# Gated linear attention: the routed log decays as three bf16 parts, and a new order of three pieces of work

### Which function is being tuned?

```python
q2 = (x @ Wqa @ Wqb).reshape(B, L, H, DK) * scale
k2 = jax.nn.softmax((x @ Wka @ Wkb).reshape(B, L, H, DK), axis=-1)
gk1 = (jax.nn.log_sigmoid(x @ Wg1a @ Wg1b + bg1) / NORMALIZER).reshape(B, L, H, DK)
gk2 = (jax.nn.log_sigmoid(x @ Wg2a @ Wg2b + bg2) / NORMALIZER).reshape(B, L, H, DK)
...
gk_e = gk2[:, None] * mfac          # mfac: one-hot of the token's expert
# within chunk_gla:
g = jnp.cumsum(gc, axis=1)
qg = qc * jnp.exp(g)
kg = kc * jnp.exp(-g)
A = jnp.einsum('cthd,cshd->chts', qg, kg)
```

### What was edited?

The routed log decays are kept once (`routed`), no longer double-buffered in f32. They are cut into three bf16 parts: ScalarE copies the high part out, VectorE subtracts it, ScalarE copies the middle part, GpSimd subtracts that into the lowest. Each running sum of the routed kind is then three bf16 matmuls, added up in PSUM, in place of one f32 matmul (which the trace shows as two instructions). `Ds` becomes bf16.

The order changes too. The transposition of finished rows (`xt`) moves from behind the decay logits of step 1 to step 2, ahead of its scores. Both halves of the key logits are emptied by VectorE in step 2, and both log decays are made in step 3.

```diff
+        routed = gk[:, 0, 1]
+        high = gk[:, 1, 1].rearrange("p t c -> p (t c)").bitcast(BF16).rearrange("p (b t c) -> p b t c", b=2, t=2)
+        middle, lowest = (sb(own, "gl_" + n, [P, 2, 2, HD], BF16) for n in ("middle", "lowest"))
+        logits = lambda b, k: routed if k else gk[:, b % 2, 0]
-        Ds = sb(own, "gl_Ds", [P, 2, 2, 2, P])
+        Ds = sb(own, "gl_Ds", [P, 2, 2, 2, P], BF16)
-        between = {5: (("y", -1, 0),), 6: (("v", 1, 0),), 7: (("v", 1, 1),)}
+        between = {2: (("xt", -2, 0),), 5: (("y", -1, 0),), 6: (("v", 1, 0),), 7: (("v", 1, 1),)}
         after = {0: (("z", 1, 0), ("z", 1, 1)),
-                 1: (("z", 1, 2), ("z", 1, 3), ("xt", -2, 0)),
+                 1: (("z", 1, 2), ("z", 1, 3)),
 # TensorE
-                    if j < 2:
-                        pe.wait_ge(s_gk, ONE + 2 * b + j + 1)
+                    if j == 0:
+                        pe.wait_ge(s_gk, ONE + b + 1)
+                    if j == 1:
+                        pe.wait_ge(s_part, ONE + b + 1)
-                            mm = nc.tensor.matmul(four[:, 0:4:3] if t == 0 else four[:, 1:3], gk[:, p, kind, t, F],
-                                                  Ds[:, p, t].rearrange("p a c -> p (a c)"), start=True, stop=True)
+                            for i, part in enumerate((high, middle, lowest)):
+                                mm = nc.tensor.matmul(four[:, 0:4:3] if t == 0 else four[:, 1:3], part[:, p, t, F],
+                                                      Ds[:, p, t].rearrange("p a c -> p (a c)"), start=(i == 0), stop=(i == 2))
 # ScalarE
+                def take_high(b):
+                    act.wait_ge(s_res, ONE + b + 1)
+                    if b >= 2:
+                        act.wait_ge(s_e, ONE + NJ * (b - 1))
+                    nc.scalar.activation(high[:, b % 2], routed, ACT.Copy).then_inc(s_hi, 1)
+                def take_middle(b):
+                    act.wait_ge(s_rest, ONE + b + 1)
+                    nc.scalar.activation(middle[:, b % 2], routed, ACT.Copy).then_inc(s_mid, 1)
...
                     if j == 4 and ahead:
+                        take_high(b + 1)
                         key_exps(b + 1)
+                    if j == 5 and ahead:
+                        take_middle(b + 1)
 # VectorE
+                def rest(b):
+                    dve.wait_ge(s_hi, ONE + b + 1)
+                    nc.vector.tensor_tensor(routed, routed, high[:, b % 2], ALU.subtract).then_inc(s_rest, 1)
...
-                    if ahead and j == 3:
-                        key_logits(b + 1, 1)
                     if 0 <= J < NSTEP:
                         mask_scores(J)
...
                     if ahead and j == 2:
                         key_logits(b + 1, 0)
-                    if ahead and j in (2, 3):
-                        log_decay(b + 1, j - 2)
+                        key_logits(b + 1, 1)
                     if j == 4 and ahead:
                         same_expert(b + 1)
                         routed_mask(b + 1)
+                    if ahead and j == 3:
+                        log_decay(b + 1, 1)
+                        log_decay(b + 1, 0)
+                    if ahead and j == 4:
+                        rest(b + 1)
 # GpSimd
+                def low(b):
+                    pool.wait_ge(s_mid, ONE + b + 1)
+                    nc.gpsimd.tensor_tensor(lowest[:, b % 2], routed, middle[:, b % 2], ALU.subtract).then_inc(s_part, 1)
...
+                    if j == 5 and ahead:
+                        low(b + 1)
```

More of the change, by code:

```diff
@@ L1426, in gated_linear_attention @@
         s_zero, s_pre, s_fm, s_lp, s_low = (sem("gl_" + n) for n in ("zero", "pre", "fm", "lp", "low"))
+        s_res, s_hi, s_rest, s_mid, s_part = (sem("gl_" + n) for n in ("res", "hi", "rest", "mid", "part"))
         E_, QK, SC, PR, O_ = 0, (1, 2), (3, 4), (5, 6), 7
@@ L1628, in logs @@
                     if b >= 1:
-                        act.wait_ge(s_gk, ONE + n - 1)
+                        act.wait_ge((s_gk, s_res)[k], ONE + b)
                     flat = ab[:, k].rearrange("p t c -> p (t c)")
-                    nc.scalar.activation(flat, gk[:, b % 2, k].rearrange("p t c -> p (t c)"), ACT.Abs).then_inc(s_abs, 1)
+                    nc.scalar.activation(flat, logits(b, k).rearrange("p t c -> p (t c)"), ACT.Abs).then_inc(s_abs, 1)
                     act.wait_ge(s_abs, ONE + n + 1)
@@ L1747, in decay_logits @@
                     dve.wait_ge(s_zp, ONE + 4 * b + n + 1)
-                    nc.vector.tensor_tensor(gk[:, b % 2, k, t], ps[:, bank_of(("z", b, n))], bias[:, k], ALU.add).then_inc(s_z, 1)
+                    if n == 2:
+                        dve.wait_ge(s_part, ONE + b)
+                    nc.vector.tensor_tensor(logits(b, k)[:, t], ps[:, bank_of(("z", b, n))], bias[:, k], ALU.add).then_inc(s_z, 1)
                 def log_decay(b, k):
                     dve.wait_ge(s_ln, ONE + 2 * b + k + 1)
-                    z = gk[:, b % 2, k].rearrange("p t c -> p (t c)")
+                    z = logits(b, k).rearrange("p t c -> p (t c)")
                     nc.vector.scalar_tensor_tensor(out=z, in0=z, scalar=0.0, in1=ab[:, k].rearrange("p t c -> p (t c)"),
-                                                   op0=ALU.min, op1=ALU.subtract).then_inc(s_gk, 1)
+                                                   op0=ALU.min, op1=ALU.subtract).then_inc((s_gk, s_res)[k], 1)
+                def rest(b):
+                    dve.wait_ge(s_hi, ONE + b + 1)
+                    nc.vector.tensor_tensor(routed, routed, high[:, b % 2], ALU.subtract).then_inc(s_rest, 1)
                 def key_logits(b, t):
```

### Where does the old version spend its time?

One profiled execution on the slowest core, in us unless ns is written; L12 is line 12 of the kernel. 1 busy time (PEld: TensorE's weight loads), 2 busy tenths in 40 slices (PEclk: granted clock), 3 DMA queues, 4 the chain that ended last, 5 costly groups with the idle time before them and its releaser, 6 DMA issues. The chain is left out here.

```text
span 2146.8 us, 39395 instructions
## 1 busy us (share of the span) xinstructions
PE 1916.9 (89%) x15688; PEld 1358.4 (63%) x15701; DVE 1489.5 (69%) x2079; ACT 1222.3 (57%) x2386; POOL 843.1 (39%) x494
## 2 busy tenths in 40 slices
PE   6999999997799776899999999998599999969998
PEld 5777776453698555656666666666366666645665
DVE  4666655766899793477776777776389999964445
ACT  4333334675454475556666666664389999963222
POOL 4222223654000462023434343444588888840000
PEclk9999999998899997889999999999599999989999
DMA  2000000000000002000000000000000000014442
GB/s 75 19 19 19 19 19 3 1 1 0 2 1 1 1 1 70 13 1 2 1 1 2 2 1 1 2 2 1 1 2 2 2 2 2 2 36 109 99 96 55
DMA packets 31332, 36.91 MB, mean 17 GB/s; under 512 B 6096, under 2 KB 19568, under 8 KB 31152
## 3 DMA queue, kind: packets, MB, share of 16 engines
q1 hardware_dynamic: 31152, 34.39, 6.5%
HBM read 31.83 MB, written 2.56 MB: 16 GB/s over the span
## 5 line engine op out<-in xcount | busy, mean ns | idle before, releaser
L2175 POOL TENSOR_TENSOR b_lg<-b_lg,b_decay 128x2048 f32<-128x2048 f32 x64 | 290.7, 4543 | 52.8 <-DVE b_lg L2139 52.7
L1861 POOL TENSOR_TENSOR gl_AT<-gl_AT 128x768 f32<-128x768 f32 x64 | 130.0, 2031 | 332.9 <-DVE gl_AT L1805 332.9
L2102 ACT ACTIVATE b_lg<-b_lg,b_nm 128x256 f32<-128x256 f32 x512 | 218.5, 504 | 6.9 <-DVE b_nm L2144 6.9
L2139 DVE TENSOR_SCALAR b_lg<-ps 128x2048 f32<-128x2048 f32 x64 | 146.7, 2292 | 40.8 <-PE ps L2004 39.6
L2021 PE MATMUL ps<-eye,b_lg 128*128 128x128 f32 x1024 | 141.6, 282 | 14.7 <-ACT b_lg L2102 13.9
L2144 DVE TENSOR_REDUCE b_nm<-b_lg 128x8 f32<-128x2048 f32 x64 | 145.7, 2276 | 1.7 <-POOL b_lg L2175 1.5
L2021 PEld LDWEIGHTS ps<-eye,b_lg 128*128 128x128 f32 x1024 | 114.5, 144 | 48.2 <-ACT b_lg L2102 23.9
L163 PE MATMUL ps<-m_diag,m_g 128*128 128x128 f32 x1024 | 128.9, 287 | 17.6 <-DVE m_g L244 15.0
L244 DVE TENSOR_TENSOR_SCAN m_g<-m_du,m_a 128x1028 f32<-128x1028 f32 x64 | 140.9, 2275 | 1.4 <-PE ps L163 0.9
L163 PEld LDWEIGHTS ps<-m_diag,m_g 128*128 128x128 f32 x1024 | 123.9, 201 | 25.2 <-DVE m_g L244 12.7
L2344 ACT ACTIVATE x_a<-ps,x_b 128x512 f32<-128x512 f32 x72 | 49.6, 690 | 137.5 <-PE ps L2296 93.9
(11 more groups left out here) (381 smaller groups left out, 4823.8 us busy)
## 6 DMA issues: line engine op xcount, KB each, us to landing
x_gb<-gate_rows SPq DMA_DIRECT2D x14, 1024.0 KB, 9.9
l_w<-in_wl SPq DMA_DIRECT2D x12, 322.0 KB, 2.9
x_res<-in_x SPq DMA_DIRECT2D x8, 256.0 KB, 4.8
x_gb<-gate_rows SPq DMA_DIRECT2D x16, 128.0 KB, 3.0
out<-x_res SPq DMA_DIRECT2D x8, 256.0 KB, 2.3
x_w<-in_x_w SPq DMA_DIRECT2D x3, 576.0 KB, 5.3
l_spread<-kw_rows SPq DMA_DIRECT2D x12, 128.0 KB, 2.4
gl_bias<-in_g_bg SPq DMA_DIRECT2D x1, 512.0 KB, 5.0
```

Of the source, the lines that this page charges most:

```text
L1861: nc.gpsimd.tensor_tensor(A[:, 0], A[:, 0], A[:, 1], ALU.add).then_inc(s_sum, 1)
L2102: ins = nc.scalar.activation(lg[:, s % LG, k // 2, k % 2], lg[:, s % LG, k // 2, k % 2], ACT.Exp, bias=nm[:, s % LG, k:k + 1])
L2139: nc.vector.tensor_scalar(lg[:, s % LG].rearrange("p g t k -> p (g t k)"), ps[:, 0:4].rearrange("p g k -> p (g k)"), -CLAMP, CLAMP, ALU.ma ...
L2175: nc.gpsimd.tensor_tensor(lg[:, s % LG].rearrange("p g t k -> p g (t k)"), lg[:, s % LG].rearrange("p g t k -> p g (t k)"), decay[:].rearr ...
```

### What were the times without the change?

| | us |
|---|---|
| median of 3 runs | 2149.55 (2146.08 to 2151.76) |
| the profiled execution, its time | 2148.63 |
| its span | 2146.8 |
| TensorE busy | 1916.9 (89%) |
| VectorE busy | 1489.5 (69%) |
| ScalarE busy | 1222.3 (57%) |
| GpSimd busy | 843.1 (39%) |

### Did it help?

Slower: a run takes 0.81% more time than it did.

The changed kernel takes 2168.01 us (2160.86 to 2170.02) against 2149.55 us: a ratio of 1.0081 over all runs, 95% interval 1.006 to 1.0102 (the two medians alone give 1.0086). The forecast was 2119 us, faster. In the profiled execution the gated linear attention, from its first matmul to the next stage's first projection, grew from 623.6 us (900.3 to 1,523.9) to 640.0 us (904.1 to 1,544.1).

A forecast was written before the change was run, and what follows sets the result against it. TensorE was taken to bound the stage, busy 94.69 of 100 us. From 2149.5 us, 46 us saved (about 30 of waits, 16 of sums) and 16 given back on VectorE made 2119 us, range 2103 to 2135.

The forecast's parts named there:

- the two old waits: TensorE's waits at the mean-square matmul (18.0 us) and the transposition (10.1 us): nearly all of about 30 us should go.
- six bf16 matmuls take about 0.68 us and hide their weight loads: Routed running sums on TensorE: 0.68 us a step instead of 1.13, 98 ns weight loads hidden behind 113 ns matmuls.
- this is worth 16 us: Shorter routed running sums on TensorE: 0.25 us saved a step over 64 steps, 16 us in all.
- the last two have room: ScalarE's two added copies and GpSimd's added subtraction per batch: both engines were said to have room for them.
- The step that failed: VectorE, crowded in steps 1 to 5 of a batch, sets the pace: 1 us a batch given back, 16 us.
- The way to the other side: Unhidden weight loads cancel the sums' saving, the ScalarE-VectorE-GpSimd chain delays the factors: about 2158 us; slower given 0.04.

### Why was the prediction wrong?

The forecast was 2119 us, 30 us faster; the kernel became 18 us slower (2168.01 against 2149.55). The stage that the change touches, the gated linear attention, grew from 623.6 to 640.0 us in the profiled executions.

**The main cause.** The new order puts two log decays of VectorE back to back, and GpSimd's addition of the two kinds of scores runs between them, while the second one waits. The pair takes 3.97 us instead of 2.35, the factors that TensorE needs come 1.5 us late, TensorE stands still, and its clock then falls in most batches. With the addition held back until both log decays are done, and nothing else different from the change, the kernel took 2131.04 us: 37 us of the change's time come from this one collision by the medians, of which the profiled executions show 30.4 in the stage (640.0 to 609.6). Without it the change is 1% faster than before (ratio 0.9901), 21.5 us against the 2152.56 us that the kernel before took beside it, where 30 had been forecast.

**That the two old waits go: right.** 18.0 us for the key logits and 10.1 us for the decay logits are both gone. The new order alone, with the addition held back, took 2135.65 us against 2152.57: 17 us of the 28 to 30 arrived, as the output projection now waits 13.6 us for GpSimd's scaling, which comes after the held addition.

**That six bf16 matmuls take about 0.68 us and hide their weight loads: right.** From the first of them to the next projection it is 0.67 us (1204.88 to 1205.55), where the f32 sum took 0.97 (1226.57 to 1227.54 before): 0.28 to 0.30 us a step, a little more than the 0.25 that was taken. The weight loads take 97 to 99 ns and the matmuls follow each other every 0.11 us.

**That this is worth 16 us: wrong by nearly all of it.** The parts alone, in the old order, took 2153.2 us, a ratio of 1.0 (0.999 to 1.001). A batch saves 1.1 us of sums and gives back 0.6 us before the gates, since ScalarE's copy of the middle part stands ahead of the silu that empties their bank (so by the timeline; no run moved the copy), and 0.3 us at the key logits; and the start of the stage takes 5.6 us more (78.4 to 84.1 us from the first matmul to the third product into the routed mask `Ds`). Only ScalarE's room on average was looked at ("the last two have room"), not where in its order the copy stands.

**The step that failed.** The forecast said that VectorE would be crowded in steps 1 to 5 of a batch and that this gives back 1 us a batch, 16 us. It counted VectorE's own work there, about 22 us, from a trace in which a log decay took 1215 ns. It didn't ask what GpSimd does at the moment at which the second log decay is to run. That costs 1.6 us of VectorE in every batch, and the collision took 37 us with the parts and 31 us without them (2166.28 to 2135.65 us for the order alone), in place of the 16. The trace of before had a sign of it: GpSimd's addition started 0.16 us after a log decay and took 2.74 us instead of 1.82. The two had collided all along, with VectorE first, and the cost fell on GpSimd, which had time. A second log decay behind the first turned that around: GpSimd, already waiting, went ahead of it, which no instruction of the old trace could show.

**The clock.** In the change TensorE is idle for 1.55 us, works for about 1 us, and is idle for 0.61 us. In the batch at 1,216 us the granted clock falls from 1.00 to 0.50 (from 2.4 to 1.2 GHz) about 1 us later and stays there for about 3 us, with the output projection at 3.21 us instead of 2.05. Such a fall comes in most batches, but not in all: those at 1,066 and 1,328 us have the same two gaps and keep the full clock. They take 36.70 us, no more than the 36.73 us of before, and six batches with the fall take 37.47. Where the fall comes as early as the end of the first gap, at 1,364 us, the batch takes 36.70 us too; there the slow matmuls fill the two short waits that follow otherwise (0.61 and 0.77 us). So in the steady batches the collision uses up what the change gained, and the clock makes the loss. With TensorE kept busy by unused matmuls in the first of the two gaps, everything else as in the change, the clock stayed at 1.00 and the kernel took 2157.46 us: the clock's part is about 10 us by the medians (6.0 us in the stage of the profiled executions), and the rest of the 37 us is the late VectorE. The forecast named no fall of the clock.

Which gaps bring the clock down stays open. A first gap of 1.55 us alone did it at 1,364 us, and one of 0.95 us does it in most batches of the new order without the parts. Gaps of 1.37 us (the change with the addition held back), of 1.59 and 0.78 us (the parts alone) and of 1.29 and 0.78 us some 7 us apart (before) leave the clock at 1.00 in every batch between 1,000 and 1,400 us. The Trainium skill, "TensorE: Matmul & The Clock Gate", section "HAM oscillation — how this bites in real kernels", describes a loop in which a wait brings the clock down again in every round. The trace of the change shows such a return, though not in every round, and filling the gap ends it.

**The ledger of the 16.4 us that the stage grew.** The third product into `Ds` came 88.2 us after the stage's start instead of 78.4: 9.8 us, of which the parts alone account for 5.6. Twelve later batches took 37.20 us each instead of 36.73: 5.6 us. The last 1 us lies at the end.

**The way to the other side** was forecast as 2158 us, by weight loads that don't hide and a late chain of parts. The loads did hide. The factors were late, but not by the chain of parts: the slow-down came by the new order alone (2166.28 us), and the parts alone left the time as it was (2153.2 us).

### What carries over to other kernels?

Before two VectorE instructions like these, with two operands in SBUF (the on-chip memory), are put back to back, look at what GpSimd is released to do during the first. If it reads SBUF too, it can go between them, and then VectorE pays; here one semaphore wait that holds GpSimd back until the pair is done was worth 37 us. An instruction that takes longer than its usual time (2.74 us instead of 1.82) can be the sign of such a collision in the old trace, even where it costs nothing yet.

A wait of TensorE can cost more than its length: read the granted clock behind it, batch by batch, as equal gaps did not always have the same effect here. And a pass given to an engine "with room" can cost what stands behind it in that engine's order, not its share of the average.

### What did the runs show of the hardware?

- VectorE's `scalar_tensor_tensor` (two f32 SBUF operands, 128x1024) and GpSimd's f32 addition (128x768) did not get on side by side. Whichever began second took about as much longer as the other still needed: GpSimd's 1.82 us became 2.73, VectorE's pair went from 2.35 to 3.97. The Trainium skill, "SBUF — State Buffer", section "SBUF: two separate sides", states this as an exclusive lock of a shared port pair, held for the whole instruction; the trace agrees. What was unexpected is the turn: GpSimd, waiting, went ahead of the second VectorE instruction, though VectorE had that one ready directly behind the first. GpSimd's scaling then lost in its turn (2.25 us instead of 1.27, waiting for the second log decay). Two VectorE additions with one operand in PSUM, the bias of the logits, kept their 1.29 us at 1201.39 us in the trace of the change, and the GpSimd addition beside them its 1.82.
- The granted clock fell to 0.50 for about 3 us around TensorE gaps of 1.55 and 0.61 us with about 1 us of matmuls between them (the change), and behind one of 0.95 us (the new order without the parts), each in most batches and not in all. Behind one of 1.37 us in each batch, in the change with the addition held back, it never did between 1,000 and 1,400 us. With the fall a batch took up to 0.8 us longer in the change (37.47 against 36.70) and 1.1 us longer in the new order without the parts (37.54 against 36.48).
